# Rope from one projection per half of a head, and the stack's rope rows in twice as many transfers

### What is the reference?

```python
def _apply_rope(x, cos, sin):
    d2 = x.shape[-1] // 2
    x1, x2 = (x[..., :d2], x[..., d2:])
    rot = jnp.concatenate([-x2, x1], axis=-1)
    return x * cos[None, None, :, :] + rot * sin[None, None, :, :]
...
k_rope = heads(x @ W_krope, ROPE_DIM)
q_rope = heads(q_c @ W_qrope, ROPE_DIM)
q_rope = _apply_rope(q_rope, cos, sin)
k_rope = _apply_rope(k_rope, cos, sin)
q = jnp.concatenate([q_content, q_rope], axis=-1)
k = jnp.concatenate([k_content, k_rope], axis=-1)
scores = jnp.einsum('bhqd,bhkd->bhqk', q, k) * scale
...
x = _layernorm(x + _L0_attn_ref(x, ...), axis=-1)
x = _layernorm(x + _L0_ffn_ref(x, ...), axis=-1)
```

### Which lines change?

Each half of a head's rope dimensions is projected once. A projection's two PSUM banks hold the first halves and the second halves; VectorE multiplies both banks with cos and sin in two rounds, and GpSimd subtracts in the first round and adds in the second, which gives the rotated first halves and the rotated second halves. TensorE makes two rope blocks a batch in place of four. The tables lose their sign and their repeated half, the prepared weights are half as large, and eight instructions that prepare them go. Since a partition now holds dimension (half, i) of heads in another arrangement, each section's rope rows go into the stack in two transfers of 16 rows, in runs of 1 KB, where one transfer of 32 rows in runs of 2 KB stood.

```diff
--- before.py
+++ after.py
@@ -27,8 +27,8 @@
 MSCALE = 32768.0
 RING = 3
 UNITS = 12
-STACK = 12 * 16
-NWEIGHTS = 14
+STACK = 18 * 16
+NWEIGHTS = 10
 NCONSTS = 22
 
 
@@ -154,7 +154,7 @@
                                       ((0, T), (T, 2 * T), (2 * T, 2 * T + C), (2 * T + C, 2 * T + C + E)))
         scaled = sb("scaled", [H, RING * T], F16)
         w_qkv = sb("w_qkv", [P, 2, QR + KR], F16)
-        w_rope = sb("w_rope", [P, 2, 2, 2, NG, P], F16)
+        w_rope = sb("w_rope", [P, 2, 2, 2, 2, P], F16)
         w_qc = sb("w_qc", [P, 2, P], F16)
         w_kv_split = sb("w_kv_split", [P, 2, 2, P], F16)
         w_kv_stack = sb("w_kv_stack", [P, 2, P], F16)
@@ -307,10 +307,11 @@
 
                 def stack(b, side, tile, at, part):
 
-                    rope = parts[:, b.par, side, part, 0:NG].rearrange("p g t -> p (g t)")
-                    rows_at = slice(3 * DC + at, 3 * DC + 3 * DR, 3)
-                    sp.dma_start(tile[rows_at, b.slot].rearrange("p (j g) t -> p j (g t)", j=4),
-                                 rope).then_inc(stacked[b.slot], 16)
+                    for half in range(2):
+                        first = 3 * DC + 3 * (DR // 2) * half + at
+                        sp.dma_start(tile[first:first + 3 * (DR // 2) - 2:3, b.slot].rearrange("p (j g) t -> p j (g t)", j=8),
+                                     parts[:, b.par, side, part, 2 * half:2 * half + 2].rearrange("p g t -> p (g t)")
+                                     ).then_inc(stacked[b.slot], 16)
                     first = DC * at
                     sp.dma_start(tile[first:first + DC, b.slot], parts[:, b.par, side, part, NG]).then_inc(stacked[b.slot], 16)
 
@@ -395,7 +396,8 @@
                         wait(pool, q_lo_made, 2 * b.idx - 1 + n)
                     else:
                         wait(pool, k_lo_made, 2 * b.idx + n - 1)
-                    g.tensor_tensor(rope_sum[:, s], rope_cos[:, s], rope_sin[:, s], ALU.add).then_inc(sum_done, 1)
+                    g.tensor_tensor(rope_sum[:, s], rope_cos[:, s], rope_sin[:, s],
+                                    ALU.add if s else ALU.subtract).then_inc(sum_done, 1)
 
                 def k_lo(b, n):
                     wait(pool, r_hi_made, 4 * b.idx + n + 1)
@@ -630,13 +632,10 @@
                 def rope_parts(m):
 
                     for side in range(2):
-                        src = raw[:, side].rearrange("p (j g i) -> p g i j", j=4, g=NG)
-                        for sw in range(2):
-                            for half in range(2):
-                                h2 = half ^ sw
-                                yield (*(w_rope[:, side, sw, k].rearrange("p g (i j) -> p g i j", j=4)
-                                         [:, :, 16 * half:16 * half + 16, :] for k in range(m + 1)),
-                                       src[:, :, 16 * h2:16 * h2 + 16, :])
+                        src = raw[:, side].rearrange("p (j g a i) -> p a g i j", j=8, g=2, a=2)
+                        for half in range(2):
+                            yield (*(w_rope[:, side, half, k].rearrange("p g (i j) -> p g i j", j=8)
+                                     for k in range(m + 1)), src[:, half])
                 for hi, src in rope_parts(0):
                     v.tensor_copy(hi, src).then_inc(dve_step, 1)
                     n[0] += 1
@@ -711,9 +710,8 @@
 
                 def rope(b, n):
                     s = n % 2
-                    for sem_in, bank, table, dst, done in ((rope_a, 0, cos_sb, rope_cos, cos_done),
-                                                           (rope_b, 1, sin_sb, rope_sin, sin_done)):
-                        dve.wait_ge(sem_in, b.idx * 4 + n + 1)
+                    for bank, table, dst, done in ((s, cos_sb, rope_cos, cos_done), (1 - s, sin_sb, rope_sin, sin_done)):
+                        dve.wait_ge((rope_a, rope_b)[bank], b.idx * 2 + (n // 2 + 1))
                         wait(dve, sum_done, 4 * b.idx + n - 1)
                         v.tensor_tensor(dst[:, s].rearrange("p (g t) -> p g t", g=2),
                                         ps_rope[:, bank].rearrange("p (g t) -> p g t", g=2),
@@ -929,21 +927,20 @@
                                        w_kv_stack[:, 1], start=True, stop=True)
                     ins.then_inc(v_ready, 1)
 
-                def rope(b, n):
-                    side = n // 2
+                def rope(b, side):
                     if side:
                         pe.wait_ge(splitT_copied, b.idx + 1)
-                    for sw, read, done in ((0, cos_done, rope_a), (1, sin_done, rope_b)):
-                        wait(pe, read, 4 * b.idx + n)
-                        for k in range(2):
-                            g = 2 * (n % 2) + k
-                            hi, lo = (w_rope[:, side, sw, m, g] for m in range(2))
+                    wait(pe, cos_done, 4 * b.idx + 2 * side)
+                    wait(pe, sin_done, 4 * b.idx + 2 * side)
+                    for half, done in ((0, rope_a), (1, rope_b)):
+                        for g in range(2):
+                            hi, lo = (w_rope[:, side, half, m, g] for m in range(2))
                             if side == 0:
                                 xh, xl = xT[:, b.slot, 0], xT[:, b.slot, 1]
                                 terms = [(hi, xh), (hi, xl), (lo, xh)]
                             else:
                                 terms = [(hi, qkvT[:, b.slot, 0]), (lo, qkvT[:, b.slot, 0])]
-                            ins = group(ps_rope[:, sw, k * T:(k + 1) * T], terms)
+                            ins = group(ps_rope[:, half, g * T:(g + 1) * T], terms)
                         ins.then_inc(done, 1)
 
                 def scores_max(b, u):
@@ -1065,8 +1062,6 @@
                             splitT_of(b)
                         if s == 3 and (b := at(-1)):
                             pv(b, 0)
-                        if s == 3 and (b := at(3)):
-                            rope(b, 1)
                         if s == 5 and (b := at(3)):
                             content(b)
                         if s == 5 and (b := at(-2)):
@@ -1074,7 +1069,7 @@
                         if s == 6 and (b := at(-2)):
                             logits_of(b)
                         if s == 6 and (b := at(3)):
-                            rope(b, 2)
+                            rope(b, 1)
                         if s == 7 and (b := at(-1)):
                             pv(b, 1)
                         if s == 8 and (b := at(-1)):
@@ -1083,8 +1078,6 @@
                             counts_of(b, at)
                         if s == 9 and (b := at(2)):
                             v_of(b, at(3) is not None)
-                        if s == 9 and (b := at(3)):
-                            rope(b, 3)
                         if s == 10 and (b := at(4)):
                             xT_of(b)
                         if s == 10 and (b := at(-1)):
@@ -1548,10 +1541,7 @@
 
     inv_freq = 1.0 / 10000.0 ** (np.arange(0, DR, 2, dtype=np.float32) / DR)
     freqs = np.outer(np.arange(T, dtype=np.float32), inv_freq)
-    angle = np.concatenate([freqs, freqs], -1)
-    sign = np.where(np.arange(DR) < DR // 2, -1, 1).astype(np.float32)
-    return [np.ascontiguousarray(np.repeat(a.T, 4, 0)).astype(np.float32)
-            for a in (np.cos(angle), np.sin(angle) * sign)]
+    return [np.ascontiguousarray(np.repeat(a.T, 8, 0)).astype(np.float32) for a in (np.cos(freqs), np.sin(freqs))]
 
 
 def kernel(**inputs):
```

### What did one profiled run look like?

The page is one execution under the profiler, slowest core; times in us unless marked ns, Lnnn a source line. Parts: engine busy times, 40 slices in busy tenths (PEclk is TensorE's granted clock), DMA queues, the critical chain, the costliest instruction groups (busy, mean ns, idle before and its releaser), DMA issues. The chain is left out here.

```text
span 1133.8 us, 30113 instructions
## 1 busy us (share of the span) xinstructions
PE 937.4 (83%) x10021; PEld 779.6 (69%) x10144; DVE 781.1 (69%) x1946; ACT 690.0 (61%) x1683; POOL 755.7 (67%) x839
## 2 busy tenths in 40 slices
PE   2579999999999999999999999883289999999300
PEld 1357777777777777777777777662189999999300
DVE  5587999999999999999999999742431111111286
ACT  1256656666666666566666565560377777777376
POOL 5665566776677667766776676335167777778475
PEclk9799999999999999999999999995599999999755
DMA  1554654565456536645654564411752323321465
GB/s 54 130 105 99 127 118 96 127 134 118 95 134 134 110 105 134 130 105 113 136 126 98 123 134 112 90 38 44 212 143 80 85 80 84 83 81 57 118 180 173
DMA packets 141315, 125.89 MB, mean 111 GB/s; under 512 B 13312, under 2 KB 109840, under 8 KB 141168
## 3 DMA queue, kind: packets, MB, share of 16 engines
q1 hardware_dynamic: 130064, 102.84, 39.5%
q0 software_dynamic: 8640, 17.97, 5.3%
q10 hardware_dynamic: 2464, 3.18, 1.0%
HBM read 32.23 MB, written 24.31 MB: 50 GB/s over the span
## 5 line engine op out<-in xcount | busy, mean ns | idle before, releaser
L542 ACT ACTIVATE p<-ps_exp 128x512 f32<-128x512 f32 x384 | 230.5, 602 | 189.6 <-PE ps_exp L984 123.2
L674 DVE TENSOR_REDUCE row_max<-ps_max 128x2 f32<-128x512 f32 x256 | 175.0, 684 | 31.8 <-PE ps_max L961 28.3
L398 POOL TENSOR_TENSOR rope_sum<-rope_cos,rope_sin 128x512 f32<-128x512 f32 x128 | 164.1, 1282 | 10.6 <-DVE rope_sin L718 10.4
L1289 POOL DMA_INDIRECT y_dram<-ys,xs x142 | 138.6, 976 | 47.7 <-issue 42.7
L1450 DVE TENSOR_TENSOR ys<-ps_y,b_sb 128x256 f32<-128x256 f32 x71 | 30.1, 424 | 196.9 <-PE ps_y L1523 195.8
L446 POOL DMA_INDIRECT xs_dram<-x,row_no x128 | 129.1, 1008 | 32.7 <-issue 31.8
L1523 PE MATMUL ps_y<-w_sb,hid 128*128 x1136 | 139.9, 277 | 3.4 <-DMA w_sb<-w 2.4
L1523 PEld LDWEIGHTS ps_y<-w_sb,hid 128*128 128x128 f32 x1136 | 133.7, 194 | 4.8 <-issue 4.0
L412 POOL TENSOR_TENSOR parts<-rope_sum,parts 128x512 f16<-128x512 f32 x64 | 74.4, 1163 | 71.0 <-ACT parts L485 71.0
L1344 ACT ACTIVATE hid<-ps_h,b_sb 128x256 f32<-128x256 f32 x284 | 111.4, 475 | 13.5 <-PE ps_h L1512 13.4
L860 PE MATMUL ps_rope<-xT,w_rope 128*128 128x256 f16 x768 | 98.4, 280 | 12.9 <-DVE rope_cos L718 12.9
(11 more groups left out here) (192 smaller groups left out, 2395.3 us busy)
## 6 DMA issues: line engine op xcount, KB each, us to landing
k_stack<-parts SPq DMA_DIRECT2D x96, 256.0 KB
q_stack<-parts SPq DMA_DIRECT2D x96, 256.0 KB
xs<-xs_dram SPq DMA_DIRECT2D x71, 132.0 KB, 2.3
y<-y_dram SPq DMA_DIRECT2D x32, 256.0 KB, 3.3
k_stack<-parts SPq DMA_DIRECT2D x96, 64.0 KB
q_stack<-parts SPq DMA_DIRECT2D x96, 64.0 KB
x_in<-x SPq DMA_DIRECT2D x32, 128.0 KB, 6.7
x_res<-x SPq DMA_DIRECT2D x32, 128.0 KB, 6.5
```

Source lines behind the costliest of these rows:

```text
L398: g.tensor_tensor(rope_sum[:, s], rope_cos[:, s], rope_sin[:, s], ALU.add).then_inc(sum_done, 1)
L542: a.activation(dst, ps_exp[:, u % 2], ACT.Exp, scale=SCALE).then_inc(exp_done, 1)
L674: v.tensor_reduce(row_max[:, 1, h:h + 2], ps_max[:, u % 2].rearrange("p (h t) -> p h t", h=2), AX.X, ALU.max).then_inc(max_done, 1)
L1289: g.indirect_dma_start(out=y_dram, out_offset=bass.IndirectOffsetOnAxis(ap=xs[:, b.slot, r, C:C + 1].bitcast(I32), axis=0), in_=ys[:, b.sl ...
```

### What were the times without the change?

| | before |
|---|---|
| time, median of 3 | 1137.81 us (1135.59 to 1138.52) |
| profiled execution | 1135.81 us, span 1133.8 us, mean granted clock 0.936 |
| TensorE busy | 937.4 us (83%) |
| VectorE busy | 781.1 us (69%) |
| GpSimd busy | 755.7 us (67%) |
| ScalarE busy | 690.0 us (61%) |
| DMA | 125.89 MB in 141315 packets |

### What did the forecast say?

TensorE and VectorE were taken as nearly tied, with VectorE's unchanged work bounding the batch after the cut. 0.65 us a batch over 31 intervals, 20 us, plus 2 us at the start gave 1116 us, range 1107 to 1131.

### What happened to the run time?

The edit saved 1.1% of the run time.

| | before | after |
|---|---|---|
| time, median of 4 | 1137.16 us (1135.59 to 1138.52) | 1125.49 us (1119.69 to 1125.77) |
| ratio, 95% interval | | 0.9886 (0.9851 to 0.992) |
| profiled execution, span | 1135.81 us, 1133.8 us | 1125.75 us, 1123.3 us |
| TensorE busy, matmuls | 937.4 us, x10021 | 887.1 us, x9409 |
| VectorE busy | 781.1 us | 764.9 us |

What follows compares the result with a forecast made beforehand.

Steps and rivals of the forecast that it cites:

- The direction: Whole kernel: faster by over 0.3% with chance 0.85, within 0.3% 0.07, slower 0.08.
- the cheapness of the transfers: Sync queue, attention stage: six added transfers a batch, some 0.6 us of issue each, fit into its idle 11.2 us.
- The step that failed: Steady attention stage: TensorE drops below VectorE; of VectorE's waits, 0.72 us a batch, 0.65 us is expected to go.
- a batch was set at 22.15 us: Steady attention stage: 288 us hold 13 of its 32 batches, so one batch takes about 22.15 us.
- its gain in 31 intervals: Attention stage: 0.65 us less a batch over 31 batch intervals, 20 us in all.
- the 2 us set down: Ahead of the first matmul: eight fewer weight-preparing instructions on VectorE give an estimated 2 us more.
- The prediction's main rival: Each batch: half-size packets cost nearly as before, stack lands late, TensorE waits about 1 us; 1169 us; slower: chance 0.08.
- 3.6 us were set down for the longer issue: Sync queue, each batch: six added transfers of some 0.6 us of issue each, 3.6 us.

### Why was the prediction half right?

The forecast was 1116 us (1107 to 1131), 22 us less than before; measured were 1125.49 us, 11.7 us less. The direction, the range and the cheapness of the transfers held. The size did not, and the step that gave it failed. That the time still lies in the range is in part luck: a good part of what was won came from two places that the argument did not have, the instructions that GpSimd holds up and a start worth more than was set down.

**The main cause of the gain is the removed query projection, eight matmuls a batch; the removed key projection, twelve matmuls, gave next to nothing in the interval of a batch.** That interval, from one batch to the next in the steady part of the attention, was 22.41 us before and 21.97 us after. With the second of the two query projections (the query's second block) put back alone it was 22.52 us and the kernel took 1136.02 us; with the second key projection put back alone it was 21.98 us and the kernel took 1127.76 us.

**The step that failed: "TensorE drops below VectorE, and then VectorE's waits for TensorE, 0.72 us a batch, go nearly all".** The first half came true: TensorE is busy 84.89 of 96 us, VectorE 91.35. But the waits hardly went: 9.3 us in 288 us before, 8.8 us after. What fell is VectorE's own busy time, which the argument took as fixed and which includes the time that an instruction is held up: over the 22 steady intervals it was 467.99 us before and 459.62 us after, 0.38 us less a batch. Which engine is fuller over a whole step did not decide. A step, the work of one interval, runs through twelve units, and TensorE and VectorE are coupled by two banks of scores, which TensorE fills and VectorE reduces, so neither gets far ahead. In units 6 to 9 TensorE, with values against probabilities, counts and transposes on top of the scores, sets the pace, and VectorE waits in units 8 and 9; from unit 10 through unit 11 and on to unit 4 VectorE does, and TensorE waits. The runs fit an interval that is the sum of the two stretches. The key's block stood at the end of unit 3, right ahead of a place where TensorE has to wait in any case; without it TensorE waits 13.6 us in 13 batches at one place (1.05 us a batch), and with the block put back that wait is filled. The query's block stood in unit 9, right ahead of the reduction of unit 10. The other side of the same coin: one more reduction of VectorE in unit 6, 0.6 us a batch, left the interval at 21.98 us and the kernel at 1124.65 us. Two smaller terms: a batch was set at 22.15 us, 13 in 288 us, where the trace has 22.41 from one to the next, which moves the sum little; and the forecast took its gain in 31 intervals, but the last five, 13 to 21 us long in either kernel, gained nothing.

**Where the query block's 0.55 us come from.** Not from its own length (1.04 us) as a whole. Timeline of VectorE and GpSimd from unit 9 on, the kernel before:

```profile
414.10 0.69 DVE L674 TENSOR_REDUCE row_max<-ps_max 128x2 f32<-128x512 f32 x1 [0.21 <-PE ps_max L961]
...
415.85 0.69 DVE L674 TENSOR_REDUCE row_max<-ps_max 128x2 f32<-128x512 f32 x1 [0.24 <-PE ps_max L961]
...
418.76 0.42 DVE L768 TENSOR_TENSOR above<-above,no_less 128x128 f32<-128x128 f32 x1
418.99 1.31 POOL L398 TENSOR_TENSOR rope_sum<-rope_cos,rope_sin 128x512 f32<-128x512 f32 x1
419.10 1.24 DVE L684 TENSOR_SCALAR neg_max<-row_max 128x32 f16<-128x32 f32 x1
...
420.44 0.69 DVE L674 TENSOR_REDUCE row_max<-ps_max 128x2 f32<-128x512 f32 x1
```

and the changed kernel:

```profile
404.89 0.69 DVE L673 TENSOR_REDUCE row_max<-ps_max 128x2 f32<-128x512 f32 x1 [0.26 <-PE ps_max L958]
...
406.32 0.69 DVE L673 TENSOR_REDUCE row_max<-ps_max 128x2 f32<-128x512 f32 x1
...
409.09 1.26 POOL L399 TENSOR_TENSOR rope_sum<-rope_cos,rope_sin 128x512 f32<-128x512 f32 x1
409.22 1.28 DVE L766 TENSOR_TENSOR above<-above,no_less 128x128 f32<-128x128 f32 x1
410.43 0.17 DVE L683 TENSOR_SCALAR neg_max<-row_max 128x32 f16<-128x32 f32 x1
...
410.70 0.69 DVE L673 TENSOR_REDUCE row_max<-ps_max 128x2 f32<-128x512 f32 x1
```

From the reduction of unit 9 to that of unit 10 it was 1.75 us and is 1.43 us: the wait of 0.24 us for TensorE is gone. From there to the first reduction behind the negated maxima it was 4.59 us and is 4.38 us. The same engine does the same work in it, but before GpSimd's sum held up the negated maxima (1.24 us where they take 0.17 alone), and now it holds up the comparison (1.28 where it took 0.42). So 0.32 + 0.21 = 0.53 us, of which only the first part was in the argument at all. With the query's second block put back into the changed kernel, the negated maxima take 1.24 us again and the comparison 0.41 us:

```profile
395.01 0.41 DVE L766 TENSOR_TENSOR above<-above,no_less 128x128 f32<-128x128 f32 x1
395.35 1.24 DVE L683 TENSOR_SCALAR neg_max<-row_max 128x32 f16<-128x32 f32 x1
```

No run takes the two parts apart.

**What took some back: 0.13 us a batch.** The one block that is left writes both banks and waits ahead of its first matmul for both of VectorE's products, where the old block waited for one of them; in unit 6 that lies in TensorE's stretch, and VectorE's wait in unit 8 grew from 3.5 to 5.3 us in 13 batches. With a wait for each bank alone that wait was 3.5 us again, the interval was 21.84 us and the kernel took 1119.87 us (ratio to the kernel before 0.9836, 0.9813 to 0.9858). The prediction did not look at what the merged block has to wait for.

**The start was worth more than the 2 us set down, and the end gave it back.** The first matmul starts at 13.12 us in place of 16.88, since VectorE splits the rope weights in eight instructions (4.3 us) in place of sixteen (7.5 us), and by the fourth batch the lead is 4.9 us. The removed blocks have their part in that: with both put back the first matmul started at 13.20 us, but the fourth batch was 1.2 us behind the kernel before. In the last five intervals 4.2 us are lost (84.93 us, before 80.77). Of these some 1.7 us go with the added transfers: for its last stack TensorE waits 3.6 us in place of 1.9. The rest goes with the granted clock, 0.89 in this stretch of this execution and 0.93 before: with the same transfers, the kernel with the key's block put back and that with VectorE's added reduction had 0.93 there and took 82.39 and 82.53 us, 1.6 and 1.8 us more than before. Why the clock was lower is not shown.

**The transfers did no harm inside the stage.** The prediction's main rival was that half-size packets cost nearly what whole ones did, which would have given 1169 us. The sync queue's idle time for the row of maxima fell from 146.0 us in 13 waits to 90.9 us in 14, 4.7 us a batch where 3.6 us were set down for the longer issue, so it fits, as forecast; and the queue q1 carried 157712 packets in place of 130064 in 40.5% of its engines' time in place of 39.5%. Half-size packets cost about half: in the trace a packet of 2 KB took 137 ns in the mean before, one of 1 KB takes 75 ns after.

### What carries over to other kernels?

Where two engines in one loop are tied and wait for each other in both directions, their total loads need not say what a cut is worth: look up in the timeline in which part of the loop each waits for the other, and price a removed block only in the part where its engine is the one waited for. A cut elsewhere turned into a new wait here. When two blocks become one, look up as well what the one must wait for before it starts.

### What did the hardware show?

Two instructions of VectorE with all operands in SBUF that start while a sum of GpSimd runs do not end before it: the comparison took 1286 ns beside the sum and 275 ns where it stood two units later, the negated maxima 1240 and 170 ns, and each ended within 0.2 us of the sum's end. An instruction that reads PSUM was not held up; it ended 0.46 us ahead of the sum beside it (the changed kernel):

```profile
421.48 1.27 POOL L399 TENSOR_TENSOR rope_sum<-rope_cos,rope_sin 128x512 f32<-128x512 f32 x1
421.62 0.67 DVE L708 TENSOR_TENSOR parts<-ps_proj,parts 128x512 f16<-128x512 f32 x1
```

The Trainium skill, page "SBUF — State Buffer", section "Who interferes with whom", says that VectorE and GpSimd share one port pair, that a VectorE instruction with two SBUF inputs contends for it with a GpSimd instruction that reads SBUF, and that the order of issue decides which of the two is blocked. This trace agrees for the comparison, which has two SBUF inputs: at 409.22 us the comparison starts 0.13 us behind the sum and ends 0.15 us behind it.

Not expected was that moving the blocked instruction away moves the loss rather than ending it. With the comparison put two units later, where no sum of GpSimd runs, and GpSimd's sum made to wait for the negated maxima, the sum held up a third instruction (836 in place of 280 ns), and the interval fell by 0.20 us where 0.6 to 0.9 had been expected; the kernel took 1119.74 us.
